# Keys, values and queries from the normalised rows by one fused weight that carries the biases, with the results copied in halves by VectorE and ScalarE

## What was changed

The weights are multiplied ahead, in the setup: the node-to-message weight times each of the key, value, query and skip weights (the skip product existed before). Since a normalised row plus one has the column sum of the weight added to every result, the setup subtracts the column sum, and adds the bias, spread over the 256 rows of the fused weight. The projection then adds one to the transposed rows, splits them into high (ScalarE) and low (VectorE) parts, and multiplies them once by the fused weight: 24 split products for each unit in place of 12 and the four records of the first product. The messages and their buffers are gone, and pj_psT exists twice. VectorE copies the results of tiles 0 and 1, ScalarE those of tiles 2 and 3, without an addition; the store follows four units behind in place of five.

```diff
@@ setup, VectorE
-                nc.vector.tensor_copy(skipT[:], psA[:, 3 * P:4 * P]).then_inc(skip_nat, 1)
-                K.kvqT.fill(nc, dve, psA[:, 0:3 * P], split, 4)
-                K.ffnT.fill(nc, dve, psC[:].rearrange("p (c o) -> p c o", c=DC), split, 6)
-                dve.wait_ge(n2m_copied, 1)
-                K.m2nT.fill(nc, dve, psB[:, D:2 * D], split, 8)
+                nc.vector.tensor_copy(kvqsT[:], psA[:]).then_inc(skip_nat, 1)
+                K.ffnT.fill(nc, dve, psC[:].rearrange("p (c o) -> p c o", c=DC), split, 4)
                 dve.wait_ge(skip_done, 1)
...
+                nc.vector.tensor_copy(kvq_f[:, 0, :], psE[:, 0:3 * C]).then_inc(kvq_parts, 1)
+                nc.vector.tensor_copy(kvq_f[:, 1, :], psF[:, 0:3 * C]).then_inc(kvq_parts, 1)
...
+                dve.wait_ge(kvq_summed, 1)
+                nc.vector.scalar_tensor_tensor(out=kvq_mid[:], in0=psD[:, 0:3 * C], scalar=-1.0, in1=K.b_kvqs[:, 0:3 * C],
+                                               op0=ALU.mult, op1=ALU.add).then_inc(kvq_parts, 1)
+                dve.wait_ge(kvq_parts, 3)
+                for c in range(DC):
+                    nc.vector.scalar_tensor_tensor(out=kvq_f[:, c, :], in0=kvq_mid[:], scalar=1.0 / D, in1=kvq_f[:, c, :],
+                                                   op0=ALU.mult, op1=ALU.add).then_inc(kvq_parts, 1)
+                dve.wait_ge(kvq_parts, 3 + DC)
+                K.kvqT.fill(nc, dve, kvq_f[:], split, 8)
@@ setup, TensorE
+                for c, ps in enumerate((psE, psF)):
+                    mm = nc.tensor.matmul(ps[:], n2m_nat[:, c * P:(c + 1) * P], kvqsT[:], start=True, stop=True)
+                mm.then_inc(skip_done, 1)
+                pe.wait_ge(kvq_parts, DC)
                 for c in range(DC):
-                    mm = nc.tensor.matmul(psD[:, P + c * C:P + (c + 1) * C], n2m_nat[:, c * P:(c + 1) * P], skipT[:],
-                                          start=True, stop=True)
-                mm.then_inc(skip_done, 1)
+                    mm = nc.tensor.matmul(psD[:, 0:3 * C], all_ones[:], kvq_f[:, c, :], start=(c == 0), stop=(c == DC - 1))
+                mm.then_inc(kvq_summed, 1)
@@ project, VectorE
-                    mid = st.back(3)
+                    mid = st.back(2)
                     if mid.valid():
-                        mid.wait(dve, m_high)
                         mid.wait_free(dve, p_done, T)
-                        nc.vector.tensor_tensor(mT[mid.s].low[:], psM[mid.s][:], mT[mid.s].high[:], ALU.subtract
-                                                ).then_inc(m_low, 1)
-                    done = st.back(4)
+                        for c in range(DC):
+                            dve.wait_ge(T_high, mid.j * DC + c + 1)
+                            nc.vector.scalar_tensor_tensor(out=xnT[mid.s].low[:, c, :], in0=psT[mid.s][c][:], scalar=1.0,
+                                                           in1=xnT[mid.s].high[:, c, :], op0=ALU.add, op1=ALU.subtract
+                                                           ).then_inc(T_low, 1)
+                    done = st.back(3)
                     if done.valid():
                         done.wait_dma_free(dve, tabs_out, 2)
-                        for n in range(0, T, 2):
-                            dve.wait_ge(p_done, done.j * T + n + 2)
-                            for to, lo, hi in ((kv_of(done), 0, 2 * C), (q_of(done), 2 * C, 3 * C)):
-                                nc.vector.tensor_tensor(
-                                    to[:, n:n + 2, :], psP[:, n:n + 2, lo:hi],
-                                    K.b_kvqs[:, lo:hi].rearrange("p (a d) -> p a d", a=1).to_broadcast([P, 2, hi - lo]),
-                                    ALU.add).then_inc(p_added, 1)
+                        dve.wait_ge(p_done, done.j * T + 2)
+                        nc.vector.tensor_copy(kv_of(done)[:, 0:2, :], psP[:, 0:2, 0:2 * C]).then_inc(first_taken, 1)
+                        nc.vector.tensor_copy(q_of(done)[:, 0:2, :], psP[:, 0:2, 2 * C:3 * C]).then_inc(first_taken, 1)
@@ project, TensorE
                     if st.valid():
                         st.wait(pe, xn_done, T)
-                        if not (st.static and st.j == 0):
-                            pe.wait_ge(T_copied, st.j * DC)
+                        st.wait_free(pe, T_low, DC)
...
-                    mid = st.back(1)
-                    if mid.valid():
-                        mid.wait(pe, T_copied, DC)
-                        mid.wait_free(pe, m_low)
-                        for c in range(DC):
-                            mm = nc.tensor.matmul(psM[mid.s][:], K.n2mT[:, c, :], xnT[mid.s][:, c, :],
+                    late = st.back(1)
+                    if late.valid():
+                        late.wait(pe, T_low, DC)
+                        for n in range(T):
+                            if n % 2 == 0 and not (late.static and late.j == 0):
+                                pe.wait_ge(second_taken if n else first_taken, late.j * 2)
+                            for c in range(DC):
+                                mm = split_matmul(nc, psP[:, n, 0:3 * C], xnT[late.s], K.kvqT,
+                                                  (slice(None), c, slice(n * P, (n + 1) * P)), (slice(None), c),
                                                   start=(c == 0), stop=(c == DC - 1))
-                        mm.then_inc(m_done, 1)
-                    late = st.back(2)
-                    if late.valid():
-                        late.wait(pe, m_low)
-                        for n in range(T):
-                            if not (late.static and late.j == 0):
-                                pe.wait_ge(p_added, (late.j - 1) * T + n // 2 * 2 + 2)
-                            split_matmul(nc, psP[:, n, 0:3 * C], mT[late.s], K.kvqT,
-                                         (slice(None), slice(n * P, (n + 1) * P)), slice(None),
-                                         start=True, stop=True).then_inc(p_done, 1)
+                            mm.then_inc(p_done, 1)
@@ project, ScalarE
+                    done = st.back(2)
+                    if done.valid():
+                        done.wait_dma_free(act, tabs_out, 2)
+                        done.wait(act, p_done, T)
+                        nc.scalar.copy(kv_of(done)[:, 2:4, :], psP[:, 2:4, 0:2 * C]).then_inc(second_taken, 1)
+                        nc.scalar.copy(q_of(done)[:, 2:4, :], psP[:, 2:4, 2 * C:3 * C]).then_inc(second_taken, 1)
                     if st.valid():
                         st.wait(act, T_done)
-                        st.wait_free(act, m_done)
+                        st.wait_free(act, p_done, T)
+                        st.wait_free(act, T_low, DC)
                         for c in range(DC):
-                            nc.scalar.copy(xnT[st.s][:, c, :], psT[c][:]).then_inc(T_copied, 1)
+                            nc.scalar.activation(xnT[st.s].high[:, c, :], psT[st.s][c][:], ACT.Identity, bias=K.one[:]
+                                                 ).then_inc(T_high, 1)
                     if st.ahead(1).valid():
-                        normalise(st.ahead(1), 0, T // 2)
-                    mid = st.back(1)
-                    if mid.valid():
-                        mid.wait(act, m_done)
-                        mid.wait_free(act, p_done, T)
-                        mid.wait_free(act, m_low)
-                        nc.scalar.copy(mT[mid.s].high[:], psM[mid.s][:]).then_inc(m_high, 1)
-                    if st.ahead(1).valid():
-                        normalise(st.ahead(1), T // 2, T)
+                        normalise(st.ahead(1), 0, T)
...
```

More of the change, by code:

```diff
@@ L250, in setup @@
         weT = t.sb("weT", [R, C])
-        skipT = t.sb("skipT_nat", [P, C])
+        kvqsT = t.sb("kvqsT", [P, 4 * C])
+        kvq_f, kvq_mid = t.sb("kvq_f", [P, DC, 3 * C]), t.sb("kvq_mid", [P, 3 * C])
         fused_s = t.sb("fused_s", [P, DC, GW + 1])
@@ L302, in setup @@
         ones_set, cols_copied, q_summed, q_folded = t.sems("all_ones_set", "cols_copied", "q_summed", "q_folded")
-        sel_set, split, fills_set, edge_set, fills_out, n2m_copied, ffn_centred = t.sems(
-            "sel_set", "weights_split", "fills_set", "edge_set", "fills_out", "n2m_copied", "ffn_centred")
+        sel_set, split, fills_set, edge_set, fills_out, kvq_parts, kvq_summed, ffn_centred = t.sems(
+            "sel_set", "weights_split", "fills_set", "edge_set", "fills_out", "kvq_parts", "kvq_summed", "ffn_centred")
         loads = [
@@ L489, in _ @@
                 dve.wait_ge(weights_turned, 4)
-                nc.vector.tensor_copy(skipT[:], psA[:, 3 * P:4 * P]).then_inc(skip_nat, 1)
-                K.kvqT.fill(nc, dve, psA[:, 0:3 * P], split, 4)
-                K.ffnT.fill(nc, dve, psC[:].rearrange("p (c o) -> p c o", c=DC), split, 6)
-                dve.wait_ge(n2m_copied, 1)
-                K.m2nT.fill(nc, dve, psB[:, D:2 * D], split, 8)
```

(76 more changed lines are left out.)

## The computation

```python
xn = _layernorm(x, axis=-1)            # 50000 x 256
m = x @ W_n2m.T                        # here x is xn; 256 -> 128
q = (m @ Wq.T + bq)                    # 128 -> 128 each
k = (m @ Wk.T + bk)
v = (m @ Wv.T + bv)
...
x_r = m @ Wskip.T + bskip              # used in a later stage
```

## The kernel as it stood

| what | value |
|---|---|
| time, median of 3 | 3234.9 us (3233.63 to 3238.19) |
| profiled execution | 3237.1 us, span 3235.1 us |
| whole span, busy | TensorE 92%, VectorE 91%, ScalarE 61%, GpSimd 73% |
| granted TensorE clock, mean | 0.977 of full speed |
| stretch 200 to 400 us (projection), busy | TensorE 187.88 us, VectorE 188.17 us, ScalarE 140.02 us, GpSimd 153.87 us |
| the same stretch | clock 1.00, DMA share 0.74, 255 GB/s |

### Its profile

One profiled execution on the slowest core, in us unless ns is written; L12 is line 12 of the kernel. 1 busy time (PEld: TensorE's weight loads), 2 busy tenths in 40 slices (PEclk: granted clock), 3 DMA queues, 4 the chain that ended last, 5 costly groups with the idle time before them and its releaser, 6 DMA issues. The chain is left out here.

```text
span 3235.1 us, 81192 instructions
## 1 busy us (share of the span) xinstructions
PE 2969.6 (92%) x19862; PEld 2681.7 (83%) x19862; DVE 2935.2 (91%) x8688; ACT 1962.1 (61%) x4144; POOL 2361.2 (73%) x2686
## 2 busy tenths in 40 slices
PE   3999999799999999999738869999999999999999
PEld 2766667798888888888625569999999999999998
DVE  6999999788888888888789969999999999999998
ACT  2767676222222222222237768888888888888886
POOL 3777776677777777777424468888888888888885
PEclk8999999899999999999869989999999999999999
DMA  5777776666666666666338833334444344444442
GB/s 165 258 252 254 255 256 231 209 198 190 190 194 195 190 190 190 193 193 194 102 119 269 270 113 118 118 118 119 119 119 119 119 117 119 118 118 115 119 119 80
DMA packets 331141, 543.83 MB, mean 168 GB/s; under 512 B 85686, under 2 KB 155022, under 8 KB 330962
## 3 DMA queue, kind: packets, MB, share of 16 engines
q1 hardware_dynamic: 272450, 433.96, 40.6%
q0 software_dynamic: 56448, 104.73, 14.1%
q10 hardware_dynamic: 2192, 4.56, 0.4%
HBM read 330.13 MB, written 214.24 MB: 168 GB/s over the span
## 5 line engine op out<-in xcount | busy, mean ns | idle before, releaser
L867 POOL DMA_INDIRECT at_kv<-kv_tab,at_idx x392 | 398.0, 1015 | 120.1 <-issue 119.1
L1595 POOL DMA_INDIRECT cb_ax<-run_tab,cb_last_edge x392 | 385.9, 984 | 136.1 <-issue 114.6
L873 POOL DMA_INDIRECT at_qd<-q_tab,at_idx x392 | 372.7, 951 | 119.5 <-issue 114.6
L1063 ACT ACTIVATE at_ex<-at_z,minus_one 128x512 f32<-128x512 f32 x196 | 141.9, 724 | 432.6 <-DVE at_z L914 432.6
L1033 PE MATMUL at_acc<-at_xn,at_phi 128*128 128x257 f32 x1568 | 371.9, 380 | 0.0
L231 POOL DMA_INDIRECT pos_tab<-pj_number,pj_pos x294 | 291.7, 992 | 81.9 <-issue 50.7
L185 PE MATMUL at_psK<-mixks_high,at_xnT_low 128*128 128x386 f32 x784 | 298.1, 380 | 37.7 <-DVE at_z L914 37.1
L1033 PEld LDWEIGHTS at_acc<-at_xn,at_phi 128*128 128x128 f32 x1568 | 288.5, 190 | 32.7
L1848 ACT ACTIVATE cb_xm<-cb_x,cb_mb,cb_rs 128x256 f32<-128x256 f32 x392 | 214.6, 595 | 142.2 <-POOL cb_mb L1614 142.2
L186 PE MATMUL at_psK<-mixks_low,at_xnT_high 128*128 128x386 f32 x784 | 266.5, 340 | 0.0
L187 PE MATMUL at_psK<-mixks_high,at_xnT_high 128*128 128x386 f32 x784 | 266.1, 339 | 0.0
(11 more groups left out here) (293 smaller groups left out, 10843.6 us busy)
## 6 DMA issues: line engine op xcount, KB each, us to landing
pj_x<-in_x_dram SPq DMA_DIRECT2D x98, 512.0 KB
kv_tab<-pj_pr SPq DMA_DIRECT2D x98, 512.0 KB
at_x<-in_x_dram SPq DMA_DIRECT2D x98, 512.0 KB
cb_x<-in_x_dram SPq DMA_DIRECT2D x196, 256.0 KB, 2.8
out_dram<-cb_y SPq DMA_DIRECT2D x196, 256.0 KB
skip_tab<-at_skip SPq DMA_DIRECT2D x98, 258.0 KB
cb_ax<-skip_tab SPq DMA_DIRECT2D x196, 129.0 KB, 3.0
q_tab<-pj_pr SPq DMA_DIRECT2D x98, 256.0 KB
```

The lines of the kernel that those rows point to most:

```text
L867: nc.gpsimd.indirect_dma_start(out=kv[st.slot(6)][:, n, :], out_offset=None, in_=K.kv_tab[:, :], in_offset=bass.IndirectOffsetOnAxis(ap=id ...
L873: nc.gpsimd.indirect_dma_start(out=qd[st.slot(6)][:, n, :], out_offset=None, in_=K.q_tab[:, :], in_offset=bass.IndirectOffsetOnAxis(ap=idx ...
L1595: nc.gpsimd.indirect_dma_start(out=ax[st.slot(8)][:, n, 0:C], out_offset=None, in_=K.run_tab[:, :], in_offset=bass.IndirectOffsetOnAxis(ap ...
```

## A guess before measuring

The prediction took TensorE to bound the projection after the change, near 5.20 us per unit, about VectorE's rate before. Its sum was 3235 - 1 (units) + 4 (setup) = 3238 us, range 3221 to 3257 us.

## Timing with the edit

Change in run time: -0.16%.

The kernel after takes 3232.26 us (median of 20 runs, 3227.13 to 3238.87), the kernel before 3237.54 us (median of 20, 3233.49 to 3242.98). The ratio is 0.9984, with a 95% interval of 0.9977 to 0.9991: about 0.16% or 5 us faster. The profiled execution after took 3232.2 us, its span is 3230.3 us (3235.1 before).

What follows compares the result with a forecast made beforehand.

Steps and rivals of the forecast that it cites:

- VectorE set the unit before: Projection stage before: VectorE, pausing only briefly, sets the rate, 5.08 us per unit, about 5.20 us with the loop's pause.
- VectorE's new unit of 4.80 us: Projection after: VectorE loses 2.63 us of work and gains 2.35 us, 5.08 - 2.63 + 2.35 = 4.80 us per unit.
- the loop's pause: Projection loop: every fourth unit adds a 0.5 us pause, 0.12 us per unit; expected on top of TensorE's work too.
- TensorE takes over: Projection after: TensorE replaces VectorE as the limit at about the same rate, its split products doubled from 12 to 24.
- At 5.20 us: Projection unit after, set by TensorE: 5.1 to 5.3 us expected, near 5.20, including any waits and the loop's pause.
- The stream without gaps: TensorE's projection unit after: transposes of 0.92 us plus 24 split products at 0.173 us, 5.07 us with no gap.
- ScalarE fits: Projection: ScalarE, at 70% in this stretch, takes the other result copies with little slack but should fit.
- The setup, 4 us: Setup: two wider full-precision products, column sum, correction and a fill of twice the size in series add 4 us once.
- The way to the other side: Projection: TensorE streams without gaps or loop pause at 5.05 us, saving 15 us less the setup's 4: 3224 us.

## Afterwards

### Why the prediction was wrong

The main cause of the measured outcome: VectorE set the projection's unit at 5.18 us, and the change took enough work from it that TensorE, with 24 split products in place of 12, sets it at 5.05 us. This saved 13.2 us over 98 units. The longer setup lets the first unit start 6.5 us later, and the drain of the pipeline and the later stages took 1.9 us more in the profiled execution; 5 us remain. That TensorE sets the unit after was shown from both sides: with the products of the low rows left out, 16 in place of 24, the kernel after became 0.59% faster, to 3215.28 us, and with VectorE's copy of the queries cut to one column it stayed at 3232.68 us.

- **VectorE set the unit before: right.** With ScalarE taking half of the result copies from VectorE, and nothing else changed but the biases of those tiles left out, the kernel before fell to 3208.03 us (ratio 0.9910), its unit to 4.84 us.
- **VectorE's new unit of 4.80 us: right.** With 16 products, where TensorE waits for VectorE's copies in each unit, the unit came out at 4.90 us with the loop's pause, where 4.80 + 0.12 = 4.92 us was forecast. The assumption in it, that a copy costs VectorE what an addition cost, held: 0.68 us for 512 columns from PSUM either way.
- **TensorE takes over: right. At 5.20 us: wrong, and this is the step that turned the forecast round.** The stream without gaps was sized at 5.07 us and measured between 5.03 and 5.11 us. On top of it the prediction put waits and the loop's pause. Neither came: the transposes of the next unit start 0.18 us behind the last product, the products' own pitch, and the waits from 200 to 500 us list none of TensorE. The pause of 0.5 us in every fourth unit is VectorE's, as its row before said, and it was carried over to TensorE without a row of TensorE. VectorE's pause now fits into its own slack: with its copy of the queries cut it waited longer for ScalarE (18.2 in place of 4.5 us), and the time stayed. The unit was 0.15 us too long in the forecast, 15 us in 98 units.
- **ScalarE fits: right.** It is busy 161.86 of 200 us and waits for TensorE in nearly every unit.
- **The setup, 4 us: mis-sized, 7.5 us.** The list of the added operations, one behind the other, was right, their sizes were not. VectorE, which had no wait there before, waits 2.61 us for the two wide products and 1.82 us for the column sum, and the rest is its own longer copies and fills. TensorE's full-precision work went at half of the pace of the projection: the two wide products take 3.75 us here, from 36.74 to 40.49 us, and two of the same shape in the projection before 1.88 us; the column sum takes 2.92 us, and took 1.56 us in an execution in which the granted clock read 1.00 for it (the lines stand in the last section). The trace before had a row for this: its granted clock reads 0.50, the lower of its two levels, from 36 to 60 us.

```profile
...
36.74 2.05 PE L562 MATMUL setup_psE<-kvqsT,n2m_nat 128*128 128x512 f32 x2 [5.66 <-DVE kvqsT L491]
38.58 1.91 PE L562 MATMUL setup_psF<-kvqsT,n2m_nat 128*128 128x512 f32 x2
41.60 2.92 PE L566 MATMUL setup_psD<-kvq_f,all_ones 128*128 128x384 f32 x4 [1.11 <-DVE kvq_f L495]
...
```

- **The way to the other side** in the prediction, TensorE streaming without a gap at 5.05 us, is what happened. It was put at a saving of 15 us less the setup's 4 us; with the setup's 7.5 us that is 7.5 us faster, and 5 us were measured.
- **The number was nearer than its parts.** The sum took 1 us off for the units, where 13.2 us came off, and added 4 us for the setup, where the later start of the first unit, the drain and the later stages took 8.4 us. The two misses, 12 and 4 us, ran against each other, which is luck: 8 us between forecast and result are what is left.

Nothing was gained by the fused weight itself. Alone, with all copies on VectorE, it took 3294.55 us, 55 us above before. It is what lets ScalarE copy without the biases, and TensorE pays for it: half of the copies moved to ScalarE are worth 32 us without it (biases of those tiles left out), and 5 us with it.

### What to carry to other kernels

When a change relieves the engine that sets a loop's pace, the gain ends at the next engine's own stream: sum that stream from the pitch of its starts, and add waits or pauses only from rows of that same engine. Where the operation that relieves one engine is paid by another that is nearly as full, most of the relief is spent at once; here 32 us (biases left out) became 5. Operations added to a stage that runs once are to be sized at the pace that TensorE shows in that stage, not at that of the long loop: here two products of the same shape took 3.75 us in the setup and 1.88 us in the projection.

### What the runs showed of the hardware

- VectorE needs the same time for a copy as for an addition when it reads PSUM, but not when it reads SBUF. In the setup after (timeline of VectorE), one cast of 512 columns and a subtraction read SBUF, and another cast reads PSUM:

```profile
...
34.84 0.42 DVE L486 CAST mixks_high<-mixk_nat 128x512 fp32r<-128x512 f32 x1
35.30 0.69 DVE L488 TENSOR_TENSOR mixks_low<-mixk_nat,mixks_high 128x512 fp32r<-128x512 f32 x1
...
36.51 0.68 DVE L178 CAST ffnT_high<-setup_psC 128x512 fp32r<-128x512 f32 x1
...
```

  The cast takes 0.42 us from SBUF, where the subtraction takes 0.69 us, and 0.68 us from PSUM. The copy of 512 columns from PSUM takes 0.68 us in the projection after, and the addition took 0.68 us there before. The Trainium skill, "VectorE: DVE Perf Modes", section "Why PSUM operands drop a tier", states that an operand in PSUM keeps VectorE at its plain rate for fp32; the trace agrees, and so dropping the addition from the copies saved VectorE nothing.
- ScalarE needs 0.69 us to add one and round 512 columns (mean of the high parts after), against 0.59 us for a plain copy of the same size. Rounding without the addition took 0.56 us before (mean of the high parts), so the longer time goes with the addition.
- TensorE's granted clock and its pace can disagree in a trace. In the setup after, the clock reads 1.00, its upper level of 2.4 GHz, from 36 to 42 us, and yet the two wide products start 1.84 us apart. With the fused weight and all copies on VectorE, a kernel with the same setup, they also start 1.84 us apart, and there the clock reads 0.50, its lower level of 1.2 GHz; TensorE had stood without work for 5.65 us before them:

```profile
...
36.27 2.05 PE L562 MATMUL setup_psE<-kvqsT,n2m_nat 128*128 128x512 f32 x2 [5.65 <-DVE kvqsT L491]
38.11 1.91 PE L562 MATMUL setup_psF<-kvqsT,n2m_nat 128*128 128x512 f32 x2
...
```

```profile
...
36.00:42.00 6.00, 4.62 (x6) 1.74 (x7) 3.32 (x10) 0.00 (x0) 0.00 (x0) 0.50 0.01 1
...
```

  With VectorE's copy of the queries cut to one column, again with the same setup, the clock rose from 0.50 to 1.00 between 39 and 40 us, as these products ended, and the column sum took 1.56 us in place of 2.92:

```profile
...
40.81 1.56 PE L566 MATMUL setup_psD<-kvq_f,all_ones 128*128 128x384 f32 x4 [1.11 <-DVE kvq_f L495]
...
```

```profile
...
40.80:42.30 1.50, 1.49 (x5) 0.68 (x5) 1.12 (x4) 0.00 (x0) 0.00 (x0) 1.00 0.02 5
...
```

  From VectorE's copy of the turned weights (kvqsT) to the end of its setup it was 14.67 us in the kernel after and in the first of these runs, and 13.16 us in the second. So the setup after has the durations of the lower level, whatever its clock row says; what was granted in that execution is not shown.
